# Mixture of experts on Trainium2: another order of TensorE's products within a pair of tiles

## The chip, the cores and the metric

The kernel runs on one core of a Trainium2 chip. Its time is that of the whole program on the device, in microseconds (us). Within the core, five engines run their own instruction streams and wait for each other through semaphores: TensorE (PE in the rows, with its weight loads as PEld), VectorE (DVE), ScalarE (ACT), GpSimd (POOL) and SyncE (SP). TensorE's clock is granted in levels, written as a share of full speed: 1.00 is 2.4 GHz, 0.50 is 1.2 GHz.

## The reference, cut to what matters

The program runs a graph network, a mixer of four layers, a dense graph layer, a mixture of experts, a second graph layer and a slice attention on 6250 nodes of 256 numbers, in float32. The change touches the mixture of experts alone. `x` there is the layer-normalised node array, and its result is added to the node array.

```python
def _shared_mlp(x, W1, b1, W2, b2, W3, b3):        # 256 -> 256 -> 128 -> 256
    h = jax.nn.relu(x @ W1 + b1)
    h = jax.nn.relu(h @ W2 + b2)
    return h @ W3 + b3

def _experts_mlp(x, eW1, eb1, eW2, eb2, eW3, eb3): # 4 experts, 256 -> 128 -> 64 -> 256
    h = jax.nn.relu(jnp.einsum('baf,efh->ebah', x, eW1) + eb1[:, None, None, :])
    h = jax.nn.relu(jnp.einsum('ebah,ehg->ebag', h, eW2) + eb2[:, None, None, :])
    o = jnp.einsum('ebag,ego->ebao', h, eW3) + eb3[:, None, None, :]
    return jnp.moveaxis(o, 0, -1)
...
```

A gate (256 -> 4, softmax) picks the two best experts of each node; a second softmax of the gates, kept for these two and divided by its sum, weighs the experts' outputs, and the shared network's output is added.

## The kernel before, in words

The 6250 nodes lie in SBUF as 50 tiles of 125, and the stage (`experts`, from L1601) works on 25 pairs of tiles, 250 nodes at a time. Each engine has its own loop over the pairs, made by the helper `pairs` (L59): `main(p)` for pair p, and ahead of it in the same turn `ahead(p + 1)` and on DVE `early(p + 2)`. What is in the program's order on an engine is what that engine runs; nothing plans it. Most of the loop is in a device loop of two pairs a turn, and the last three pairs are written out.

TensorE does for each pair, in this order before the change:

- `turn_pair` (L285) of the *next* pair: four transposes ("turns") of the normalised tiles h into the bank `psT`; ACT copies them to `hT` (`affine_evacuate`, L296), once the output products of the pair before are done.
- `sW1`: 2 blocks of the shared first layer, then `eW1`: 4 blocks, one for each expert. A block (`blk`) is written to one of three PSUM banks of a ring, 128 x 250; ACT reads it out with a Relu into `hid`. In float32 a product is two passes of TensorE, so a block with two halves of the contraction is four rows in the trace.
- `logits_of`: the gates' logits of the *next* pair, products with 4 moving columns, into the bank `gate`. DVE then works out the weights of the experts (`gates`, 15 steps, with two exponentials on ACT in between) and leaves them in `w5`, whose fifth column is 1.
- turns of the weights `w5` of this pair into the bank of the output `o` (5 rows); ACT copies them to `w5T`.
- `S2`: the shared second layer; `E2`: the experts' second layer, 2 blocks, with two experts side by side in each.
- `spread`: two products of `w5T` (5 rows of contraction) with a constant, which spread each weight over the 64 rows of its expert. DVE multiplies E2's `hid` with it: `gated`.
- the output products into `o`, for each of the two tiles: `sW3` with the shared `hid`, `b3` with `w5T` (5 rows), `eW3` with `gated` (two products). TensorE waits for `gated` (semaphore `scaled`) in front of all of them. DVE adds `o` to the node array and makes the statistics.

DVE's order in a pair is: normalise pair p + 2, `gated` of pair p, `gates` of pair p + 1, add and statistics of pair p. ACT's order is: copy hT of the next pair, six Relus, copy `w5T`, three Relus, the two exponentials of the next pair's gates.

Of the kernel before, what the change touches and what calls it, by code (L numbers as in the profile page):

```python
# [21 lines left out]
HALVES = D // 128  # L22
TP = 125
NT = NODES // TP
PAIRS = NT // 2
PT = 2 * TP
# [1566 lines left out]
EXPERTS, TOP = 4, 2  # L1593
# [7 lines left out]
def experts(nc, G):  # L1601
# [3 lines left out]
    S1, E1, S2, E2, BLOCKS, BANKS = 0, 2, 6, 7, 9, 3  # L1605
    sems = dict(weights=0, const=0, gate_read=1, blk=0, blk_done=BANKS, gate_ps=0, gate=0, gate_exp=0, gate_w=0, w_turned=2, w_sb=1,
                spread=0, scaled=0, o=2, x_done=2, **hT_sems())
    with phase(nc, "moe", sems) as (block, s, sb, ps):
# [7 lines left out]
        h, hT = sb("h", [TP, 2, 2, D]), sb("hT", [128, 2, HALVES, PT])  # L1616
# [100 lines left out]
        @block.scalar  # L1717
        def _(act):
            act.wait_ge(s["weights"], 16 * LOADS_N)

            def relu(p, n):
                act.wait_ge(s["blk"], BLOCKS * p + n + 1)
                act.activation(hid[:, n, :], ring[:, n % BANKS, 0:PT], ACT.Relu, bias=bias[:, n:n + 1]
                               ).then_inc(s["blk_done"], 1)

            def main(p, b):
                for n in range(E1 + EXPERTS):
                    relu(p, n)
                act.wait_ge(s["w_turned"], p + 3)
                act.copy(w5T[:], o[0:EXPERTS + 1, b, 0:PT]).then_inc(s["w_sb"], 1)  # L1730
                for n in range(S2, BLOCKS):
                    relu(p, n)
                if not isinstance(p, int) or p + 1 < PAIRS:
                    exponentials(p + 1)

            def exponentials(p):
                act.wait_ge(s["gate_w"], 2 * p + 1)
                act.activation(ge[:], d[:], ACT.Exp).then_inc(s["gate_exp"], 1)
                act.wait_ge(s["gate_w"], 2 * p + 2)
                act.activation(ge[:], g[:], ACT.Exp).then_inc(s["gate_exp"], 1)  # L1740

            def ahead(p, b):
                affine_evacuate(act, s, psT, hT, None, None, p, b, (s["o"], p + 1))
                if isinstance(p, int) and p == 0:
                    exponentials(0)
            pairs(act, main, ahead)

        @block.tensor
        def _(pe):
# [12 lines left out]
            def main(p, b):  # L1762
                x = [hT[:, b, c, :] for c in range(HALVES)]

                def blk(n, products):
                    pe.wait_ge(s["blk_done"], BLOCKS * p + n + 1)
                    for lo, hi, k, last_k, w, r in products:
                        mm = pe.matmul(ring[lo:hi, n % BANKS, 0:PT], w, r, start=(k == 0), stop=(k == last_k))
                    mm.then_inc(s["blk"], 1)
                for n in range(2):  # L1770
                    blk(S1 + n, [(0, 128, c, 1, sW1[:, c, n * 128:(n + 1) * 128], x[c]) for c in range(HALVES)])
                for e in range(EXPERTS):
                    blk(E1 + e, [(0, 128, c, 1, eW1[:, e, c, :], x[c]) for c in range(HALVES)])
                if not isinstance(p, int) or p + 1 < PAIRS:
                    logits_of(p + 1, 1 - b)
                pe.wait_ge(s["gate"], 15 * p + 15)
                pe.wait_ge(s["x_done"], p + 1)
                pe.wait_ge(s["w_sb"], p + 1)
                for t in range(2):
                    mm = pe.transpose(o[0:EXPERTS + 1, b, t * TP:(t + 1) * TP], w5[:, b, t, :],  # L1780
                                      G["ident"][0:TP, 0:TP])
                mm.then_inc(s["w_turned"], 1)
                blk(S2, [(0, 128, c, 1, sW2[:, c, :], hid[:, S1 + c, :]) for c in range(HALVES)])
                pe.wait_ge(s["blk_done"], BLOCKS * p + 6 + BANKS)
                for r in range(2):
                    blk(E2 + r, [(64 * k, 64 * k + 64, 0, 0, eW2[:, 2 * r + k, :], hid[:, E1 + 2 * r + k, :]) for k in range(2)])
                pe.wait_ge(s["w_sb"], p + 2)
                for r in range(2):
                    mm = pe.matmul(spread[:, 0, r * PT:(r + 1) * PT], sel[:, r].rearrange("k e g -> k (e g)"), w5T[:],
                                   start=True, stop=True)  # L1790
                mm.then_inc(s["spread"], 1)
                pe.wait_ge(s["scaled"], p + 1)
                for t in range(2):
                    cols = slice(t * TP, (t + 1) * TP)
                    for k, (l, r) in enumerate(((hid[:, S2, cols], sW3[:]), (w5T[:, cols], b3[:]),
                                                (gated[:, 0, cols], eW3[:, 0, :]), (gated[:, 1, cols], eW3[:, 1, :]))):
                        mm = pe.matmul(o[0:TP, b, t * D:(t + 1) * D], l, r, start=(k == 0), stop=(k == 3))
                mm.then_inc(s["o"], 1)
            def ahead(p, b):
                turn_pair(pe, G, s, h, psT, p, b)  # L1800
                if isinstance(p, int) and p == 0:
                    logits_of(0, 0)
            pairs(pe, main, ahead)


MW = 128
# [982 lines left out]
```

## Time and profile before

| | us |
|---|---|
| median of three runs | 7091.6 (7086.9 to 7094.9) |
| profiled execution | 7077.8 |
| span of its trace | 7076.1 |
| mean granted TensorE clock over the span | 0.904 |
| busy: PE / DVE / POOL / ACT | 5435.8 / 3882.4 / 3876.2 / 2032.0 |

The experts' stage lies at about 3760 to 4220 us of the span. A share of busy time is an average over stages with different limits, so the stage is read by itself: by the rows of one product that comes once in a pair, by the view that gives each engine's busy time and the granted clock in a stretch, and by the instructions in order of time. In the timeline a row may stand for several instructions in a row (x8), its first number is the start of the first of them, its second the time to the end of the last. Ends of matmuls include a latency, so lengths of pieces are best taken as differences of starts.

### The profile page before, as it was taken

Reading aid. Unit: us, or ns where it says so; the run is one execution under the profiler, and the core shown is the slowest. Engines: PE = TensorE matmul, PEld = TensorE weight load, DVE = VectorE, ACT = ScalarE, POOL = GpSimd, SP = SyncE. Lnnn points to the kernel's source line nnn. Section 1 sums busy time; section 2 is a strip of 40 time slices with the busy share of each in tenths; the row PEclk is TensorE's granted clock in tenths of the full one; section 3 lists DMA queues with packets and bytes.
Section 4 is the critical chain, followed back from the end, with each engine's and each line's share of the span. In section 5 each row is a group of like instructions: output and inputs, shape, how many; then the busy total and the mean of one; then the engine's idle time right before and its main releaser. Section 6 shows DMA issues by size and latency. Waiting matters only on the chain. (4 is left out here: it accounts for less than half of the span.)

```text
span 7076.1 us, 116678 instructions
## 1 busy us (share of the span) xinstructions
PE 5435.8 (77%) x22570; PEld 4028.4 (57%) x22571; DVE 3882.4 (55%) x11957; ACT 2032.0 (29%) x4762; POOL 3876.2 (55%) x3584
## 2 busy tenths in 40 slices
PE   0367899699987999799768989777777437777898
PEld 0256777577766777588655658544444223334556
DVE  3464555455554555444353324677777477777563
ACT  0143444444453444433212321222222110000221
POOL 0345777277755777277630000477777418888542
PEclk9898999899998999899887779888788659999898
DMA  4344666366644665266530001699999715553001
GB/s 142 73 98 87 112 114 111 69 114 112 117 91 86 113 114 110 62 110 110 89 119 19 0 5 63 201 312 312 313 311 309 200 48 166 165 165 105 7 0 41
DMA packets 500043, 866.14 MB, mean 122 GB/s; under 512 B 71357, under 2 KB 346196, under 8 KB 499016
## 3 DMA queue, kind: packets, MB, share of 16 engines
q0 software_dynamic: 222912, 450.13, 30.7%
q1 hardware_dynamic: 277032, 414.86, 18.5%
q8 instruction: 42, 0.69, 0.0%
q14 instruction: 57, 0.47, 0.0%
HBM read 579.51 MB, written 285.27 MB: 122 GB/s over the span
## 5 line engine op out<-in xcount | busy, mean ns | idle before, releaser
L2004 POOL DMA_INDIRECT scores_rows<-kv_d,scores_idx x848 | 833.9, 983 | 1013.1 <-ACT scores_idx L1201 755.9
L1450 POOL DMA_INDIRECT edge_sums<-both_e_comb,both_e_sidx x600 | 956.9, 1595 | 306.5 <-issue 160.1
L2054 PE MATMUL scores_qe_ps<-Q,scores_hotT 125*128 x1696 | 719.6, 515 | 280.3 <-DVE scores_prod L2067 241.3
L1436 POOL DMA_INDIRECT both_e_rows<-xn_d,both_e_didx x600 | 602.3, 1004 | 524.8 <-DVE both_e_didx L1399 289.3
L1243 POOL TENSOR_TENSOR sum_wr<-sum_rows,MK_SC 128x264 f32<-128x264 f32 x848 | 601.8, 720 | 306.1 <-DMA sum_rows<-v_steps_d 213.4
L1256 PE MATMUL sum_sums_ps<-sum_wr,sum_hot 128*125 128x264 f32 x1696 | 551.4, 423 | 159.0 <-POOL sum_wr L1243 97.5
L2054 PEld LDWEIGHTS scores_qe_ps<-Q,scores_hotT 125*128 125x128 f32 x1696 | 323.1, 237 | 488.5 <-issue 471.5
L816 PE MATMUL both_hid_ps<-both_hbT,m_W 128*128 128x250 f32 x2400 | 569.7, 380 | 6.7 <-ACT both_hbT L724 6.6
L838 PE MATMUL both_ff_ps<-m_W,both_gelu 128*125 128x256 f32 x2400 | 567.3, 379 | 0.4
L1478 PE MATMUL both_e_bank_ps<-both_e_rows,both_e_same 128*128 128x257 f32 x1200 | 382.4, 400 | 176.4 <-ACT both_e_comb L1489 174.4
L1256 PEld LDWEIGHTS sum_sums_ps<-sum_wr,sum_hot 128*125 128x125 f32 x1696 | 251.7, 186 | 458.5 <-POOL sum_wr L1243 361.8
L1489 ACT COPY both_e_comb<-both_e_bank_ps 128x257 f32<-128x257 f32 x600 | 223.3, 372 | 964.0 <-DMA edge_sums<-both_e_comb,both_e_sidx 912.5
L838 PEld LDWEIGHTS both_ff_ps<-m_W,both_gelu 128*125 128x125 f32 x2400 | 450.2, 188 | 68.8 <-ACT both_gelu L748 1.6
L816 PEld LDWEIGHTS both_hid_ps<-both_hbT,m_W 128*128 128x128 f32 x2400 | 450.6, 193 | 63.2 <-ACT both_hbT L724 8.5
L2067 DVE TENSOR_TENSOR scores_prod<-scores_rows,scores_qe_ps 128x256 f32<-128x256 f32 x848 | 356.0, 420 | 160.0 <-DMA scores_rows<-kv_d,scores_idx 126.5
L1269 DVE TENSOR_TENSOR acc<-acc,sum_sums_ps 125x264 f32 x848 | 362.3, 427 | 139.5 <-PE sum_sums_ps L1256 90.0
L2024 ACT COPY scores_hotT<-scores_turned_ps 125x128 f32<-125x128 f32 x848 | 225.6, 266 | 649.7 <-PE scores_qe_ps L2054 639.1
L1478 PEld LDWEIGHTS both_e_bank_ps<-both_e_rows,both_e_same 128*128 128x128 f32 x1200 | 202.7, 189 | 301.7 <-issue 286.6
L2073 DVE TENSOR_REDUCE scores_part<-scores_prod 128x8 f32<-128x256 f32 x848 | 349.5, 412 | 0.1
L1424 DVE TENSOR_TENSOR both_e_sidx<-both_e_tmp,src_all 128x8 int32<-128x8 f32 x75 | 12.6, 168 | 564.9 <-DMA edge_sums<-both_e_comb,both_e_sidx 564.6
L748 ACT ACTIVATE both_gelu<-both_hid_ps,m_b 128x250 f32<-128x250 f32 x600 | 271.7, 472 | 106.4 <-PE both_hid_ps L816 103.5
L2041 PE MATMUL scores_turned_ps<-ident,scores_hot 128*125 128x128 f32 x850 | 289.1, 340 | 9.8 <-DVE scores_hot L1194 9.6
(624 smaller groups left out, 10782.4 us busy)
## 6 DMA issues: line engine op xcount, KB each, us to landing
v_steps_d<-scores_rows SPq DMA_DIRECT2D x212, 528.0 KB
sum_rows<-v_steps_d SPq DMA_DIRECT2D x212, 528.0 KB, 3.5
both_e_srow<-src_tiles SPq DMA_DIRECT2D x75, 512.0 KB, 3.8
both_qin<-q_d SPq DMA_DIRECT2D x75, 250.0 KB
q_d<-both_q SPq DMA_DIRECT2D x75, 250.0 KB
scores_rows<-kv_d,scores_idx POOLq DMA_INDIRECT x848
edge_sums<-e_zero POOLq DMA_DIRECT2D x8, 1606.2 KB, 26.1
kv_d<-proj_kv SPq DMA_DIRECT2D x25, 507.8 KB
```

What stands on the lines that cost most here:

```text
L816: last = pe.matmul(hid[:, n % 2, 0:PT], M["W1"][:, c, n * 128:(n + 1) * 128], hbT[:, b, c, :], start=(c == 0), stop=(c == HALVES - 1))
L838: last = pe.matmul(bank_ff[0:TP, 0, t * D:(t + 1) * D], gelu[:, n, t * TP:(t + 1) * TP], M["W2"][:, n, :], start=(n == 0), stop=(n == bloc ...
L1243: pool.tensor_tensor(heads(wr[:, slot, :]), heads(rows[:, u // LOAD, u % LOAD, :]), w.unsqueeze(2).to_broadcast([EP, H1, HEAD + 1]), ALU.m ...
L1256: pe.matmul(sums[0:TP, slot, 0:VW], hot[:, u, :], wr[:, slot, :], start=True, stop=True).then_inc(s["summed"], 1)
L1269: v.tensor_tensor(a, a, sums[0:TP, u % SUM_SLOTS, 0:VW], ALU.add).then_inc(s["added"], 1)
L1436: pool.indirect_dma_start(self.rows[:, u, 0:D], None, self.G["xn_d"], bass.IndirectOffsetOnAxis(ap=self.didx[:, b, u:u + 1], axis=0)).then ...
L1450: pool.indirect_dma_start(self.acc[u % REPLICAS], bass.IndirectOffsetOnAxis(ap=self.sidx[:, b, u:u + 1], axis=0), self.comb[:, u % self.sl ...
L1478: pe.matmul(self.bank[:, 0, 0:D + 1], self.same[:, b, u, :], self.rows[:, u, :], start=True, stop=True).then_inc(s["e_mm"], 1)
L2004: pool.indirect_dma_start(rows[:, u, :], None, kv_d, bass.IndirectOffsetOnAxis(ap=idx[:, u // 4, u % 4:u % 4 + 1], axis=0)).then_inc(ring[ ...
L2054: pe.matmul(qe[:, u % 4, 0:D], hotT[:, u % 2, :], tile_of(Q, n[u % 4]), start=True, stop=True).then_inc(s["q_ps"], 1)
L2067: v.tensor_tensor(prod[:, u % 2, :], rows[:, u, 0:D], qe[:, u % 4, 0:D], ALU.mult).then_inc(s["prod"], 1)
L2073: v.tensor_reduce(part[:, u % 4, :], prod[:, u % 2, :].rearrange("p (h e) -> p h e", e=HEAD), X_AXIS, ALU.add).then_inc(s["part"], 1)
```

## The change

Only the programs of TensorE and ACT within `experts` change. On TensorE:

- the gates' logits of the next pair are put between the shared and the expert blocks;
- the turns of the weights are put between the second and the third expert;
- the spread is put ahead of E2, behind S2;
- the turns of a pair come two pairs ahead instead of one, and stand between E2 and the output products of pair p;
- the wait for `gated` stands in front of the first `eW3` product instead of the first `sW3` product, which now waits for its Relu (S2) alone.

On ACT the copy of `w5T` comes after four Relus instead of six, and the copy of hT (now of pair p + 2, once the six first-layer blocks of pair p are done) stands behind the last Relu, ahead of the two exponentials. The first two pairs are turned and copied before the loop. DVE's and SP's programs stay as they are.

```diff
@@ scalar
-                for n in range(E1 + EXPERTS):
+                for n in range(E1 + 2):
                     relu(p, n)
                 act.wait_ge(s["w_turned"], p + 3)
                 act.copy(w5T[:], o[0:EXPERTS + 1, b, 0:PT]).then_inc(s["w_sb"], 1)
-                for n in range(S2, BLOCKS):
+                for n in range(E1 + 2, BLOCKS):
                     relu(p, n)
+                if not isinstance(p, int) or p + 2 < PAIRS:
+                    affine_evacuate(act, s, psT, hT, None, None, p + 2, b, (s["blk"], BLOCKS * p + E1 + EXPERTS))
                 if not isinstance(p, int) or p + 1 < PAIRS:
                     exponentials(p + 1)
...
@@ tensor
-                for e in range(EXPERTS):
-                    blk(E1 + e, [(0, 128, c, 1, eW1[:, e, c, :], x[c]) for c in range(HALVES)])
                 if not isinstance(p, int) or p + 1 < PAIRS:
                     logits_of(p + 1, 1 - b)
+                for e in range(2):
+                    blk(E1 + e, [(0, 128, c, 1, eW1[:, e, c, :], x[c]) for c in range(HALVES)])
...
                 mm.then_inc(s["w_turned"], 1)
+                for e in range(2, EXPERTS):
+                    blk(E1 + e, [(0, 128, c, 1, eW1[:, e, c, :], x[c]) for c in range(HALVES)])
                 blk(S2, [(0, 128, c, 1, sW2[:, c, :], hid[:, S1 + c, :]) for c in range(HALVES)])
-                pe.wait_ge(s["blk_done"], BLOCKS * p + 6 + BANKS)
-                for r in range(2):
-                    blk(E2 + r, ...)
                 pe.wait_ge(s["w_sb"], p + 2)
                 for r in range(2):
                     mm = pe.matmul(spread[:, 0, r * PT:(r + 1) * PT], sel[:, r].rearrange("k e g -> k (e g)"), w5T[:],
                                    start=True, stop=True)
                 mm.then_inc(s["spread"], 1)
-                pe.wait_ge(s["scaled"], p + 1)
+                pe.wait_ge(s["blk_done"], BLOCKS * p + 6 + BANKS)
+                for r in range(2):
+                    blk(E2 + r, ...)
+                if not isinstance(p, int) or p + 2 < PAIRS:
+                    turn_pair(pe, G, s, h, psT, p + 2, b)
                 for t in range(2):
...
+                        if t == 0 and k == 0:
+                            pe.wait_ge(s["blk_done"], BLOCKS * p + S2 + 1 + BANKS)
+                        if t == 0 and k == 2:
+                            pe.wait_ge(s["scaled"], p + 1)
                         mm = pe.matmul(o[0:TP, b, t * D:(t + 1) * D], l, r, start=(k == 0), stop=(k == 3))
```

What stands in a row on TensorE before the change, from the third expert block of a pair to its spread (`moe_gate` are the logits, `ident,moe_w` the turns of the weights, `moe_hid,moe_sW` is S2, `moe_hid,moe_eW` is E2):

```order
L1766 REGISTER_ALU
L1768 MATMUL moe_ring_ps<-moe_hT,moe_eW 128x250 x2
L1754 REGISTER_ALU
L1758 MATMUL moe_gate_ps<-moe_gW,moe_hT 125x4 x4
L1776 ISA
L1780 MATMUL moe_o_ps<-ident,moe_w 5x125 x2
L1766 REGISTER_ALU
L1768 MATMUL moe_ring_ps<-moe_hid,moe_sW 128x250 x2
L1784 REGISTER_ALU
L1766 REGISTER_ALU
L1768 MATMUL moe_ring_ps<-moe_hid,moe_eW 64x250 x4
L1789 MATMUL moe_spread_ps<-moe_w5T,moe_sel 128x250 x2
```

And after it, from the last shared block to the third expert block:

```order
L1773 MATMUL moe_ring_ps<-moe_hT,moe_sW 128x250 x2
L1759 REGISTER_ALU
L1760 REGISTER_ALU
L1763 MATMUL moe_gate_ps<-moe_gW,moe_hT 125x4 x4
L1771 REGISTER_ALU
L1773 MATMUL moe_ring_ps<-moe_hT,moe_eW 128x250 x2
L1771 REGISTER_ALU
L1773 MATMUL moe_ring_ps<-moe_hT,moe_eW 128x250 x2
L1781 ISA
L1782 REGISTER_ALU
L1785 MATMUL moe_o_ps<-ident,moe_w 5x125 x2
L1771 REGISTER_ALU
```

The gates stand right behind the shared blocks, and two expert blocks lie between them and the turns of the weights.

The second place on TensorE is the end of a pair. Before, from the spread to the turns of the next pair (L291, `moe_psT`):

```order
L1789 MATMUL moe_spread_ps<-moe_w5T,moe_sel 128x250 x2
L1797 MATMUL moe_o_ps<-moe_sW,moe_hid 125x256
L1797 MATMUL moe_o_ps<-moe_b,moe_w5T 125x256
L1797 MATMUL moe_o_ps<-moe_eW,moe_gated 125x256 x2
L1797 MATMUL moe_o_ps<-moe_sW,moe_hid 125x256
L1797 MATMUL moe_o_ps<-moe_b,moe_w5T 125x256
L1797 MATMUL moe_o_ps<-moe_eW,moe_gated 125x256 x2
L287 ISA
L291 MATMUL moe_psT_ps<-ident,moe_h 128x125 x4
```

After, from S2 to the first tile's outputs:

```order
L1773 MATMUL moe_ring_ps<-moe_hid,moe_sW 128x250 x2
L1793 MATMUL moe_spread_ps<-moe_w5T,moe_sel 128x250 x2
L1796 REGISTER_ALU
L1771 REGISTER_ALU
L1773 MATMUL moe_ring_ps<-moe_hid,moe_eW 64x250 x4
L287 ISA
L291 MATMUL moe_psT_ps<-ident,moe_h 128x125 x4
L1806 REGISTER_ALU
L1809 MATMUL moe_o_ps<-moe_sW,moe_hid 125x256
L1809 MATMUL moe_o_ps<-moe_b,moe_w5T 125x256
L1809 MATMUL moe_o_ps<-moe_eW,moe_gated 125x256 x2
```

The spread has gone ahead of E2, and the turns stand between E2 and the outputs.

On ACT, behind the last Relu of a pair, stand before the change the two exponentials, and then the copy of hT of the next pair:

```order
L1723 ACTIVATE moe_hid<-moe_ring_ps,moe_bias 128x250
L1737 ISA
L1738 ACTIVATE moe_ge<-moe_d 125x8
L1739 REGISTER_ALU
L1740 ACTIVATE moe_ge<-moe_g 125x8
L298 REGISTER_ALU
L303 COPY moe_hT<-moe_psT_ps 128x250 x2
```

After it:

```order
L1723 ACTIVATE moe_hid<-moe_ring_ps,moe_bias 128x250
L298 REGISTER_ALU
L303 COPY moe_hT<-moe_psT_ps 128x250 x2
L1727 ISA
L1728 ACTIVATE moe_ge<-moe_d 125x8
L1729 REGISTER_ALU
L1730 ACTIVATE moe_ge<-moe_g 125x8
```

The copy of hT is of the pair two ahead and has changed places with the exponentials.

## Rows read from the trace of the kernel before

**Rows 1.** The first line of the profile.

```profile
span 7076.1 us, 116678 instructions
```

**Rows 2.** The product gated over the run; then the stretch, engines' busy us, clock, DMA.

```profile
L1706 DVE TENSOR_TENSOR moe_gated<-moe_hid,moe_spread_ps x25: 674/675/676, 3777.3 to 4212.9; 128x500 f32<-128x500 f32 x25
...
3777.30:4212.90 435.60, 415.02 (x1668) 298.96 (x1668) 135.84 (x572) 133.45 (x334) 0.00 (x0) 0.80 0.00 0
```

**Rows 3.** Waits between 3777.3 and 4212.9: us in total, times, longest.

```profile
PE moe_o_ps L1797 <- DVE moe_gated L1706: 20.7, 24, 0.9
```

**Rows 4.** Stretches of one microsecond: PE, PEld, DVE, ACT, POOL busy, clock.

```profile
3981.00:3982.00 1.00, 1.00 (x4) 0.82 (x3) 0.86 (x6) 0.00 (x0) 0.00 (x0) 0.56 0.00 0
...
3988.00:3989.00 1.00, 1.00 (x7) 0.89 (x6) 0.84 (x3) 0.47 (x1) 0.00 (x0) 1.00 0.00 0
```

**Rows 5.** The last pair: its stretch with the clock, then its timeline.

```profile
4202.90:4220.00 17.10, 14.50 (x65) 10.08 (x64) 3.55 (x7) 4.42 (x10) 0.00 (x0) 1.00 0.00 0
...
4206.27 3.54 PE L1768 MATMUL moe_ring_ps<-moe_hT,moe_eW 128*128 128x250 f32 x16
...
4209.65 0.38 PE L1780 MATMUL moe_o_ps<-ident,moe_w 125*5 125x125 f32 x2
...
4209.87 1.01 PE L1768 MATMUL moe_ring_ps<-moe_hid,moe_sW 128*128 128x250 f32 x4
...
4210.81 1.06 PE L1768 MATMUL moe_ring_ps<-moe_hid,moe_eW 128*64 128x250 f32 x8
4210.92 1.47 ACT L1723 ACTIVATE moe_hid<-moe_ring_ps,moe_bias 128x250 f32<-128x250 f32 x3 [0.36 <-PE moe_ring_ps L1768]
...
4211.80 1.10 PE L1789 MATMUL moe_spread_ps<-moe_w5T,moe_sel 5*128 5x250 f32 x4
4212.95 0.67 DVE L1706 TENSOR_TENSOR moe_gated<-moe_hid,moe_spread_ps 128x500 f32<-128x500 f32 x1 [6.50 <-PE moe_spread_ps L1789]
...
4213.68 0.70 PE L1797 MATMUL moe_o_ps<-moe_sW,moe_hid 128*125 128x256 f32 x2 [0.77 <-DVE moe_gated L1706]
...
4214.92 1.13 PE L1797 MATMUL moe_o_ps<-moe_eW,moe_gated 128*125 128x256 f32 x4
...
4215.89 0.59 PE L1797 MATMUL moe_o_ps<-moe_sW,moe_hid 128*125 128x256 f32 x2
...
4217.04 1.13 PE L1797 MATMUL moe_o_ps<-moe_eW,moe_gated 128*125 128x256 f32 x4
```

**Rows 6.** The mixer's stage: a stretch with its clock, and two rows of PE's timeline.

```profile
700.00:1200.00 500.00, 449.33 (x2102) 368.11 (x2100) 274.91 (x1065) 226.44 (x471) 375.60 (x290) 1.00 0.62 114
...
912.48 1.89 PE L838 MATMUL both_ff_ps<-m_W,both_gelu 128*125 128x256 f32 x8
915.13 0.67 PE L1478 MATMUL both_e_bank_ps<-both_e_rows,both_e_same 128*128 128x257 f32 x2 [0.77 <-ACT both_e_comb L1489]
```

**Rows 7.** Timeline of a pair in the middle of the stage.

```profile
3996.72 0.68 DVE L1706 TENSOR_TENSOR moe_gated<-moe_hid,moe_spread_ps 128x500 f32<-128x500 f32 x1 [7.56 <-PE moe_spread_ps L1789]
...
4001.29 0.17 DVE L1700 TENSOR_TENSOR moe_w<-moe_d,moe_z 125x8 f32<-125x8 f32 x1
...
4004.99 1.04 PE L291 MATMUL moe_psT_ps<-ident,moe_h 125*128 125x125 f32 x4
...
4005.44 0.69 DVE L992 TENSOR_TENSOR X<-X,moe_o_ps 125x512 f32 x1 [3.98 <-PE moe_o_ps L1797]
...
4005.83 3.14 PE L1768 MATMUL moe_ring_ps<-moe_hT,moe_sW 128*128 128x250 f32 x8
4006.07 0.64 ACT L303 COPY moe_hT<-moe_psT_ps 128x250 f32<-128x250 f32 x2 [5.41 <-PE moe_psT_ps L291]
...
4007.15 0.72 DVE L281 TENSOR_SCALAR moe_h<-X,rstd,shift 125x256 f32 x2
...
4012.19 0.93 PE L1758 MATMUL moe_gate_ps<-moe_gW,moe_hT 128*125 128x4 f32 x8
...
4012.98 0.37 PE L1780 MATMUL moe_o_ps<-ident,moe_w 125*5 125x125 f32 x2
```

## What the change was predicted to do

> **What bounds the kernel now.** I read the page's first line and its times, then the stretch of the changed stage, its waits and its timeline. The span is 7076.1 us [rows 1], and the profiled execution took 7077.8 us; the median of the runs shown is 7091.6 us, 13.8 us more. The change is inside one stage, so I read that stage alone. The row of the product `gated` gives its length: 25 of them, the first at 3777.3, the last at 4212.9 us, so 24 periods in 435.6 us, 18.15 us for a pair [rows 2]. The view by stretches over the same 435.6 us shows what fills them: PE is busy 415.0 us, DVE 135.8, ACT 133.5, and no DMA moves [rows 2]. TensorE bounds the stage. It has two faults. It waits once in each pair, in front of the first output product, for DVE's `gated`: 20.7 us over 24 pairs, 0.9 us each [rows 3]. And its mean granted clock is 0.80 [rows 2]: of the two levels 1.0 (2.4 GHz) and 0.5 (1.2 GHz) it spends 40% of the stage at the lower.
>
> The rows of single microseconds say where the clock falls [rows 4]: 0.56 in the microsecond from 3981, soon behind a wait, and 1.00 again from 3988, when the outputs, the turns and most shared products of the next pair have run. Ahead of each fall lie, in one piece, the gates (4 columns), the turns of the weights (5 rows), the spread (5 rows) and the wait, with only two short dense blocks among them; then come output products of which every fourth has 5 rows. The last pair is the counter-example: it has no gates ahead of its wait, and the clock is 1.00 from before its shared products to its end [rows 5]. Another stage shows that waits of this size alone do not pull the clock down: there TensorE waits 0.77 us behind eight dense passes of 1.89 us, and the clock is 1.00 over 500 us although PE is busy only 449 [rows 6].
>
> **A pair at full clock, before.** The last pair gives most pieces from the differences of its starts [rows 5]: sixteen expert passes 3.38 us (4206.27 to 4209.65), so the eight shared ones 1.69; turns of weights 0.22; S2 0.94; E2 0.99; four spread passes as long as the four of S2, 0.94; output products 2.21 for the first tile (4213.68 to 4215.89) and 1.15 + 0.97 = 2.12 for the second (1.15 to its last four passes at 4217.04, and 0.97 for these, as the same four take in the first tile, 4214.92 to 4215.89), together 4.33. Gates 0.79 (4012.19 to 4012.98); the four turns of the normalised pair took 0.84 us at clock 0.50 (4004.99 to 4005.83), so 0.42 at full [rows 7]. Sum: 3.38 + 1.69 + 0.22 + 0.94 + 0.99 + 0.94 + 4.33 + 0.79 + 0.42 = 13.70 us. From the first spread pass to the first output product are 1.88 us, 0.94 of them a gap. 13.70 + 0.94 = 14.64; the measured 18.15 x 0.80 = 14.5. So the account closes: about 1 us is wait, 3.5 us is the low clock.
>
> **The change, part by part.** No product, copy or DMA is added or removed, and POOL and SP have nothing to do here.
>
> 1. *Spread ahead of E2; turns, shared and bias products ahead of the wait.* DVE's `gated` now waits last for the two Relus on E2. Before: E2 ends at about 4211.8, the three Relus end at 4210.92 + 1.47 = 4212.39, `gated` starts at once after the spread and takes 0.67 [rows 5]. After: E2 ends at T, Relus at T + 0.6, `gated` starts 0.15 later and ends at T + 1.4, TensorE could go at T + 1.5. It has by then the turns (0.42), one shared product and the one with 5 rows (1.24 together, 4213.68 to 4214.92), 1.66 us. So the wait goes; its value lies between 0 and, if a switch of operands costs less than I read, 0.3 us a pair. I take 0.05. Should the cover go, up to the old 0.9 comes back.
>
> 2. *Gates between the shared and the expert blocks, weights' turns between the second and third expert.* The gates only move. The turns of the weights need w of this pair, which DVE finishes 4.7 us after `gated` starts (3996.72 to 4001.29 + 0.17) [rows 7]. In the new order they come 0.7 + 0.97 + 2.12 + 1.69 + 0.79 + 1.69 = 8.0 us after it: 3.3 us of cover. Cost 0.
>
> 3. *Turns of the pair two ahead, and their evacuation before the exponentials on ACT.* Behind the two hT copies (0.64 us) [rows 7] stand the exponentials, behind these the Relus of the next pair. The copies follow the last Relu and end at about T + 1.3, before `gated` ends, and what the exponentials need comes behind `gated`: nothing is delayed. The second exponential lies ahead of w on DVE's chain, so it ends under 4.7 us after `gated` starts; the next pair's first block is ready 0.7 + 0.97 + 2.12 + 0.85 = 4.6 after it. Cost 0, and with three ring banks one late Relu would still be hidden. DVE must normalise pair p+3 before its turns: adding, statistics and normalising take 2.4 us (4005.44 to 4007.15 + 0.72) behind w, so end some 7.2 us after `gated` starts; the turns come at 13. Cost 0.
>
> 4. *The clock.* The thin pieces now lie singly: 1.69 dense, gates 0.79, 1.69 dense, turns 0.22, 2.6 dense, spread 0.94, E2 dense, turns 0.42, then outputs. The longest piece without dense columns is 1 us; before, gates to the end of the wait were 0.79 + 0.22 + 0.94 + 0.99 + 1.88 = 4.8 us with 1.9 dense in them. The nearest rows are [rows 6], where gaps of that length between dense blocks leave 1.00, and the last pair [rows 5]. I take 1.00 from the first pairs on. Bounds: 1.00 above, and below 0.70, less than the 0.80 of now, since a dense run is cut too (D below).
>
> The Trainium skill, TensorE: Matmul & The Clock Gate, Part 4, says a transpose does not count as activity for the gate; by it the turns lengthen the thin piece between E2 and the outputs by 0.42 us. No row here shows whether they count; it raises my chance of a partly low clock a little.
>
> **Sum.** New period 13.70 + 0.05 = 13.75 us. 24 x (18.15 - 13.75) = 105.6 us. Ends: the last pair saves its wait, the first about 0.4: 1.3 together. 107 us off: 7077.8 - 107 = 6971 for a profiled execution, and 7091.6 - 107 = 6985 for the median.
>
> **Rivals.**
> A, the forecast: clock 1.00, wait gone, 6985 us, chance 0.76.
> B: the clock falls in some pairs, mean 0.90, above all in the outputs, which keep their 5-row passes. For it: at 0.50 these products do not lift the clock [rows 4]. Period 13.75 / 0.90 = 15.3, 69 us off, 7023 us. Chance 0.09.
> C: only the wait goes and the clock's share stays 0.80. Period 13.75 / 0.80 = 17.2, 23 us off, 7069 us. Against it are [rows 5, 6]. Chance 0.07. The Trainium skill's same page, in Why this matters for your kernels, ties a fall to idle gaps between bursts, longer than any here; by that rule an order could not mend it. The trace has the falls with waits of 0.9 us, so here it disagrees.
> D, slower: what lifts the clock is the unbroken dense run of sW1 and eW1, 5.1 us at full and twice that at half, and the new order cuts it into pieces with gates and turns between. Then it rises later, or never. It decides at mean clock 13.75 / 18.15 = 0.76; at 0.70 the period is 19.6, +36 us, 7128 us; at 0.50 throughout it is 27.5, +224 us. Against it: the rise at 3988 comes within the shared products, before the long expert run [rows 4], and in the new order these eight passes still stand in one piece. Chance 0.04.
> E: the order as written is what TensorE runs, but a new wait of some 4 us a pair (for w, or for hT behind the exponentials) takes the place: 7080 to 7100 us. Against it are the 3.3 us and 6 us of cover. Chance 0.04, half of it slower.
>
> **Numbers.** A alone: between no wait and shorter switches (6973) and 0.3 us of wait (6991), and runs of a kernel lie within 4 us of their median; 6970 to 6998. To take in part of B the range goes to 7012. Under 0.2%, 14 us, a measurement of this kernel tells nothing. Faster: A, B and C, 0.92, and a little of E; same 0.03; slower D and part of E, 0.05.
>
> **What would show it.** The row of `gated`: 24 periods in about 330 us. Granted clock over it 1.00; 0.9 or less is B, 0.80 C, below 0.76 D. In the list of waits the one of the output products for `gated` gone or under 0.3 us. A wait of the weights' turns on DVE, or of the ring products on ACT, would be E. If the period is 13.7 and the time still does not fall by 100 us, another stage gave it back, which would make the prediction wrong.

## The result, and the profile after

| | before | after |
|---|---|---|
| median, us | 7090.0 (7086.9 to 7094.9) | 6976.9 (6972.8 to 6983.0) |
| profiled execution | 7077.8 | 6980.1 |
| span of its trace | 7076.1 | 6978.4 |
| mean granted clock over the span | 0.904 | 0.915 |

The change makes the kernel faster by 1.55%: the ratio is 0.9845, with a 95% interval of 0.9831 to 0.9859. The forecast was 6985 us, range 6970 to 7012, reckoned from a median of three runs, 7091.6 us; a fourth brought it to 7090.0. Timed again, beside the last of the experiments, the changed kernel took 6980.3 us and the one before 7079.7 (ratio 0.9852, 0.9834 to 0.9871), so the gain lies between 99 and 113 us by medians.

The rows of `gated` and of the stage's stretch answer to [rows 2]; in the stretch the columns are its length, the busy us of PE, PEld, DVE, ACT and POOL, the granted clock, and the DMAs' share and GB/s. This is the changed kernel.

```profile
L1706 DVE TENSOR_TENSOR moe_gated<-moe_hid,moe_spread_ps x25: 674/676/676, 3794.2 to 4125.5; 128x500 f32<-128x500 f32 x25
...
3794.20:4125.50 331.30, 331.20 (x1668) 247.83 (x1666) 135.88 (x573) 130.77 (x334) 0.00 (x0) 1.00 0.00 0
```

24 periods in 331.3 us are 13.80 us a pair, 18.15 before. TensorE is busy for 331.2 of 331.3 us, and the clock is 1.00 all through. DVE's and ACT's work in it is the same as before, to 3 us. In the list of waits between 3770 and 4105 us the row of [rows 3], an output product that waits for `gated`, is gone from PE. What is left is a weight load (waited for, us in total, times, longest):

```profile
PEld moe_o_ps L1809 <- DVE moe_gated L1706: 7.7, 23, 0.3
```

A pair in TensorE's timeline of the changed kernel, to be read beside [rows 5] and [rows 7]:

```profile
3992.14 1.85 PE L1773 MATMUL moe_ring_ps<-moe_hT,moe_sW 128*128 128x250 f32 x8
3993.83 0.93 PE L1763 MATMUL moe_gate_ps<-moe_gW,moe_hT 128*125 128x4 f32 x8
3994.62 1.94 PE L1773 MATMUL moe_ring_ps<-moe_hT,moe_eW 128*128 128x250 f32 x8
3996.39 0.38 PE L1785 MATMUL moe_o_ps<-ident,moe_w 125*5 125x125 f32 x2
3996.61 1.86 PE L1773 MATMUL moe_ring_ps<-moe_hT,moe_eW 128*128 128x250 f32 x8
3998.30 1.01 PE L1773 MATMUL moe_ring_ps<-moe_hid,moe_sW 128*128 128x250 f32 x4
3999.24 1.11 PE L1793 MATMUL moe_spread_ps<-moe_w5T,moe_sel 5*128 5x250 f32 x4
4000.28 1.06 PE L1773 MATMUL moe_ring_ps<-moe_hid,moe_eW 128*64 128x250 f32 x8
4001.27 0.65 PE L291 MATMUL moe_psT_ps<-ident,moe_h 125*128 125x125 f32 x4
4001.75 0.60 PE L1809 MATMUL moe_o_ps<-moe_sW,moe_hid 128*125 128x256 f32 x2
4002.28 0.69 PE L1809 MATMUL moe_o_ps<-moe_b,moe_w5T 5*125 5x256 f32 x2
4002.90 1.13 PE L1809 MATMUL moe_o_ps<-moe_eW,moe_gated 128*125 128x256 f32 x4
4003.87 0.59 PE L1809 MATMUL moe_o_ps<-moe_sW,moe_hid 128*125 128x256 f32 x2
...
4005.98 1.85 PE L1773 MATMUL moe_ring_ps<-moe_hT,moe_sW 128*128 128x250 f32 x8
...
4010.24 0.38 PE L1785 MATMUL moe_o_ps<-ident,moe_w 125*5 125x125 f32 x2
```

Each start follows from the one before without a gap; from one first shared product to the next are 13.84 us. (The mean of 24 is lower, since the last pairs have no turns or gates left to do for a next one; the last period is 12.76 us.) And on DVE and ACT of the same pair:

```profile
4001.89 0.67 DVE L1706 TENSOR_TENSOR moe_gated<-moe_hid,moe_spread_ps 128x500 f32<-128x500 f32 x1 [6.49 <-ACT moe_hid L1723]
4001.95 0.64 ACT L303 COPY moe_hT<-moe_psT_ps 128x250 f32<-128x250 f32 x2
...
4006.47 0.17 DVE L1700 TENSOR_TENSOR moe_w<-moe_d,moe_z 125x8 f32<-125x8 f32 x1
```

`gated` now waits for the Relu of E2 on ACT and no more for the spread. It ends at 4002.56, and the first eW3 product starts at 4002.90.

Outside these 24 periods the trace gives some of it back. The start of the stage became longer: from the first turns (3775.8) to the first `gated` (3794.2) are 18.4 us, before 15.1 (3762.2 to 3777.3). The two stretches differ in their clock, 0.76 before (first row) and 0.65 in the changed kernel (second row):

```profile
3762.20:3777.30 15.10, 14.18 (x66) 11.54 (x66) 4.14 (x22) 7.31 (x17) 0.00 (x0) 0.76 0.01 2
...
3775.80:3794.20 18.40, 17.53 (x71) 14.20 (x72) 4.14 (x22) 7.25 (x17) 0.00 (x0) 0.65 0.00 1
```

At the stage's end, from the last `gated` (4125.48) to the last addition (4129.49) are 4.0 us, before 5.25. So the stage gains 104.3 - 3.3 + 1.2 = 102.2 us. The profiled executions differ by 97.7: the stages ahead of this one took 13.6 us more, those behind it 9.0 less, and neither is touched by the change.

### The profile page after: what moved, and what is told of

Read it like the earlier page. It is cut to its first block and busy times, and to the rows that moved or that the text cites. A ratio compares the mean times of both kernels' runs of the same rounds, so it can differ in the third digit from the quotient of the medians.

```text
span 6978.4 us, 116671 instructions
## 1 busy us (share of the span) xinstructions
PE 5356.7 (77%) x22570; PEld 3985.8 (57%) x22571; DVE 3881.0 (56%) x11957; ACT 2028.8 (29%) x4762; POOL 3875.5 (56%) x3584
```

## The experiments

Eleven runs were made: ten other kernels, and the changed kernel again. For each, the row of its stretch gives the period (its length by 24) and the clock. A thin pass is one with few rows or few columns, such as the spread's with 5 rows or the gates' with 4 columns; a dense one has nearly all of both. The times of the kernel before beside them were 7072.9 us (the first four runs below), 7079.7 (the spread alone ahead of E2, and the last two) and 7082.6, a single run (the other four).

### The wait alone

The kernel before, with the wait moved in front of the first eW3 product:

```diff
-                pe.wait_ge(s["scaled"], p + 1)
...
+                        if t == 0 and k == 0:
+                            pe.wait_ge(s["blk_done"], BLOCKS * p + S2 + 1 + BANKS)
+                        if t == 0 and k == 2:
+                            pe.wait_ge(s["scaled"], p + 1)
```

> The order of before, with one thing of the change: TensorE waits for `gated` in front of the first eW3 product instead of the first sW3 product. The shared and the 5-row product, 1.24 us, cover the 0.94 us of the gap. Theory G (thin pieces gathered in one run pull the clock down, so the interleaving is what brings it back): the run of gates, turns of weights, S2, E2, spread stays as it is, so the clock of the stage stays near 0.80 and only the wait goes: period 13.75 / 0.80 = 17.2 us, 20 to 25 us off the time of before. Theory W (the wait is what tips a run that is thin already; without it the clock holds): clock 1.00, period 13.8 us, the same time as the whole change, 105 to 110 us off. I lean to W, 6 to 4, since the last pair of before, without gates but with its wait, held 1.00, so that the run is not far from holding.

```profile
L1706 DVE TENSOR_TENSOR moe_gated<-moe_hid,moe_spread_ps x25: 674/674/676, 3774.6 to 4104.7; 128x500 f32<-128x500 f32 x25
...
3774.60:4104.70 330.10, 330.10 (x1669) 248.36 (x1670) 135.74 (x573) 133.27 (x334) 0.00 (x0) 1.00 0.00 0
```

Period 13.75 us, clock 1.00. The time is 6973.8 us against 7072.9, ratio 0.9863 (0.9842 to 0.9883), the whole gain. These few lines do all that the change does. Theory G falls for this kernel: gates, turns of weights, S2, E2 and spread stand in one run as before, and the clock holds.

### The gates alone

The kernel before, with `logits_of(p + 1, 1 - b)` between the shared and the expert blocks:

```diff
+                if not isinstance(p, int) or p + 1 < PAIRS:
+                    logits_of(p + 1, 1 - b)
                 for e in range(EXPERTS):
                     blk(E1 + e, ...)
-                if not isinstance(p, int) or p + 1 < PAIRS:
-                    logits_of(p + 1, 1 - b)
```

> The order of before, with the gates' logits put between the shared and the expert blocks and nothing else; the wait for `gated` stays in front of the outputs. Theory G: the thin run loses 0.79 us of 4.8, the clock rises in part, to 0.90 or more, period 16.2 us or less. Theory W: gates are not what matters, the clock stays 0.80 and the period 18.1 us. A third view (the dense run of 5.1 us is what lifts the clock, and the gates cut it): clock below 0.80, period above 18.2 us.

```profile
3793.40:4229.50 436.10, 415.46 (x1668) 297.39 (x1668) 135.74 (x572) 130.77 (x334) 0.00 (x0) 0.80 0.00 0
...
PE moe_o_ps L1797 <- DVE moe_gated L1706: 20.7, 24, 0.9
```

Period 18.17 us, clock 0.80, 20.7 us of wait: in nothing different from before. With the wait there, taking 0.79 us of gates out of the run does not help; nor does cutting the dense run hurt.

### The wait put back into the changed kernel

```diff
                         if t == 0 and k == 0:
                             pe.wait_ge(s["blk_done"], BLOCKS * p + S2 + 1 + BANKS)
-                        if t == 0 and k == 2:
                             pe.wait_ge(s["scaled"], p + 1)
```

> The changed kernel with the wait for `gated` put back in front of the first sW3 product; all else interleaved as in the change. The turns cover 0.5 us, so about 0.95 us of wait come back in each pair. Theory G: the clock stays 1.00, period 13.8 + 0.95 = 14.75 us, 23 us more than the changed kernel. Theory W: with a wait of the old size the clock falls in some or all pairs: 0.8 to 0.95, period 15.5 to 18 us.

```profile
L1706 DVE TENSOR_TENSOR moe_gated<-moe_hid,moe_spread_ps x25: 674/675/676, 3775.3 to 4136.5; 128x500 f32<-128x500 f32 x25
...
3775.30:4136.50 361.20, 340.79 (x1665) 251.15 (x1664) 135.77 (x572) 130.76 (x334) 0.00 (x0) 0.99 0.00 0
...
PE moe_o_ps L1808 <- DVE moe_gated L1706: 19.8, 24, 1.4
```

Period 15.05 us, clock 0.99. The wait is as large as before (19.8 us in all), and the clock bears it. So theory W in its plain form falls too: a wait of this size pulls the clock down in the old order and hardly in the new.

The 0.99 is no small loss in every pair. Over the first 23 periods, 14.88 us each, the clock is 1.00; it falls once, in the last period, which takes 19.0 us:

```profile
3775.30:4117.50 342.20, 323.29 (x1607) 239.27 (x1606) 130.73 (x550) 125.93 (x322) 0.00 (x0) 1.00 0.00 0
4117.50:4136.50 19.00, 17.50 (x58) 11.89 (x58) 5.04 (x22) 4.84 (x12) 0.00 (x0) 0.73 0.00 1
...
4118.40 1.07 PE L1808 MATMUL moe_o_ps<-moe_sW,moe_hid 128*125 128x256 f32 x2 [1.44 <-DVE moe_gated L1706]
```

The last two pairs have no turns of a later pair to do. E2 alone stands between spread and wait there, and the wait is 1.44 us instead of 0.80.

### Gates and turns of the weights put back

The changed kernel, with these two behind the fourth expert block again, and ACT's copy of `w5T` behind six Relus:

```diff
+                for e in range(EXPERTS):
+                    blk(E1 + e, ...)
                 if not isinstance(p, int) or p + 1 < PAIRS:
                     logits_of(p + 1, 1 - b)
-                for e in range(2):
-                    blk(E1 + e, ...)
...
-                for e in range(2, EXPERTS):
-                    blk(E1 + e, ...)
```

> The changed kernel with the gates' logits and the turns of the weights put back behind the fourth expert block (on ACT the copy of w5T behind six Relus again). The spread stays ahead of E2 and the wait stays covered. Theory G: gates, turns, S2, spread are together again, the clock falls in part, 0.85 to 0.95, period 14.5 to 16 us. Theory W: no wait, so the clock stays 1.00 and the period 13.8 us.

```profile
3785.40:4114.60 329.20, 329.10 (x1668) 248.09 (x1666) 135.71 (x572) 133.29 (x334) 0.00 (x0) 1.00 0.00 0
```

Period 13.72 us, clock 1.00: 0.09 us a pair less than the changed kernel. The half of the change that gives it its name, gates and weights' turns between dense blocks, is worth nothing here.

### Both put back

The two edits above together, so that of the change only the spread ahead of E2 and the turns behind E2 are left, with the wait in its old place.

> The changed kernel with both undone: the wait for `gated` in front of the first sW3 product, and gates and turns of weights behind the fourth expert block. What is left of the change is the spread ahead of E2 and the turns behind E2. If these two are what let the clock bear the wait (E2 and the turns then stand, dense, between the thin run and the wait): clock 0.95 to 1.00, period about 15 us, as with the wait alone put back. If the gates between the dense blocks were what did it: clock about 0.80, period 17.5 to 18.5 us.

```profile
3796.50:4155.70 359.20, 338.75 (x1665) 251.52 (x1664) 135.93 (x572) 133.49 (x334) 0.00 (x0) 0.99 0.00 0
3796.50:4136.80 340.30, 321.25 (x1607) 239.56 (x1606) 130.95 (x551) 128.65 (x322) 0.00 (x0) 1.00 0.00 0
...
PE moe_o_ps L1806 <- DVE moe_gated L1706: 19.8, 24, 1.4
```

359.2 us are 14.97 us a period, clock 0.99; again it is 1.00 over the first 23 periods (second row) and falls in the last. What lets the clock bear the wait is therefore the other half: E2 and the turns between the spread and the wait. Which of the two does it, this run does not say.

### The spread alone ahead of E2

The kernel before with spread and E2 exchanged; the turns stay at the head of the pair.

```diff
-                pe.wait_ge(s["blk_done"], BLOCKS * p + 6 + BANKS)
-                for r in range(2):
-                    blk(E2 + r, ...)
                 pe.wait_ge(s["w_sb"], p + 2)
                 for r in range(2):
                     mm = pe.matmul(spread[:, 0, r * PT:(r + 1) * PT], ...)
                 mm.then_inc(s["spread"], 1)
+                pe.wait_ge(s["blk_done"], BLOCKS * p + 6 + BANKS)
+                for r in range(2):
+                    blk(E2 + r, ...)
                 pe.wait_ge(s["scaled"], p + 1)
```

> The order of before with the spread put ahead of E2 and nothing else: the turns stay at the head of the pair, the wait in front of all outputs. `gated` now waits for the Relus of E2, so the wait grows to 1.4 to 1.5 us (before 0.9). If E2 between spread and wait is what lets the clock bear the wait: clock 0.95 to 1.00, period about 15.1 us. If the turns behind E2 are needed as well, or if only the sum of wait and thin work counts: the sum is as long as before and 0.5 us longer, clock 0.80 or below, period 18 to 20 us, slower than before by up to 40 us. I hold the second for likelier.

```profile
L1706 DVE TENSOR_TENSOR moe_gated<-moe_hid,moe_spread_ps x25: 674/674/676, 3771.4 to 4180.9; 128x500 f32<-128x500 f32 x25
...
3771.40:4180.90 409.50, 378.58 (x1668) 275.90 (x1668) 135.74 (x573) 133.27 (x334) 0.00 (x0) 0.88 0.00 0
3826.40:3871.90 45.50, 41.62 (x210) 31.20 (x210) 17.21 (x73) 16.75 (x42) 0.00 (x0) 1.00 0.00 0
...
PE moe_o_ps L1797 <- DVE moe_gated L1706: 30.8, 24, 1.4
```

Period 17.06 us, clock 0.88, and 7037.3 us against 7079.7 in one run: faster than before, not slower as I held likelier. Neither expectation met the mean, which is a mix: twelve of the 24 periods take 15.2 us, as the first had it (the second row has three of them, with the clock at 1.00), the others 16.8 to 20.0. The wait grew to 1.28 us a pair, and still the clock is higher than before, so what stands between the thin passes and the wait counts as well as their lengths. With a wait of this length E2 alone between them is not enough for 1.00; whether it would be with a wait of 0.8 us was not tried.

### Passes of 5 rows, without a wait

The changed kernel with the spread issued three times:

```diff
-                for r in range(2):
+                for r in (0, 1) * 3:
                     mm = pe.matmul(spread[:, 0, r * PT:(r + 1) * PT], ...)
```

> The changed kernel with the spread's products issued three times (the same values written again): 8 more passes of 5 rows, 8 x 0.211 = 1.7 us of TensorE work a pair, without any wait. Theory N (the clock counts only work on many rows; passes of 5 rows are to it what a wait is): the clock falls, to 0.65 to 0.85, period 18 to 21 us. Theory I (the clock falls only for idle time, as the Trainium skill's page TensorE: Matmul & The Clock Gate has it in Why this matters for your kernels): TensorE is never idle here, clock 1.00, period 13.8 + 1.7 = 15.5 us.

```profile
3781.60:4219.40 437.80, 437.70 (x1859) 318.96 (x1857) 135.98 (x572) 131.27 (x335) 0.00 (x0) 0.84 0.00 0
```

TensorE is busy for 437.7 of 437.8 us, and its clock is 0.84; the period is 18.24 us. There is no idle time, and the clock falls all the same, with 12 spread passes of 5 rows in a pair where the changed kernel has 4 and holds 1.00. The Trainium skill, TensorE: Matmul & The Clock Gate, Why this matters for your kernels, ties a fall to idle gaps between bursts of matmuls. TensorE has no such gap here, so by that rule the period would be 15.5 us; the measurement decides against it.

### Transposes

The changed kernel with the four turns between E2 and the outputs issued five times:

```diff
                 if not isinstance(p, int) or p + 2 < PAIRS:
+                    pe.wait_ge(s["h_ready"], 2 * (p + 2) + 2)
+                    pe.wait_ge(s["hT_ready"], p + 3)
+                    for _ in range(4):
+                        for c in range(HALVES):
+                            for t in range(2):
+                                pe.transpose(psT[:, 0, c * 250 + t * TP:c * 250 + (t + 1) * TP],
+                                             h[:, b, t, c * 128:(c + 1) * 128], G["ident"][0:TP, 0:TP])
                     turn_pair(pe, G, s, h, psT, p + 2, b)
```

> The changed kernel with the four turns between E2 and the outputs issued five times: 16 more transposes of 125 rows, 16 x 0.107 = 1.7 us of TensorE work a pair, as much as three spreads add. If a transpose does not count as activity (the Trainium skill's page TensorE: Matmul & The Clock Gate, Part 4), the clock falls as with the three spreads, 0.65 to 0.85, period 18 to 21 us. If transposes of 125 rows count like products, clock 1.00, period 15.5 us; I hold this for likelier, 8 to 2, since the low stretches of the kernel before held few turns and those next to the outputs did not delay the rise.

```profile
3794.20:4164.70 370.50, 370.40 (x2036) 287.29 (x2033) 135.94 (x573) 128.25 (x334) 0.00 (x0) 1.00 0.00 0
```

Period 15.44 us, clock 1.00. The same 1.7 us of TensorE's time that pulled the clock to 0.84 as 5-row passes leave it at 1.00 as transposes of 125 rows in float32. So these transposes do not act on the clock as 5-row passes do. (They stand behind E2, the added spread passes ahead of it, so the two runs differ in place as well.) The Trainium skill, TensorE: Matmul & The Clock Gate, Part 4, says that the full clock does not engage for a transpose, since it does not count as busy in the same way. With 20 of them in a pair the clock of this trace stays at 1.00, so it does not bear this out.

### A wait of the old size in the new place

The changed kernel with two more products on DVE, into tiles that nobody reads, ahead of `gated`:

```diff
+                for junk in (junk_a, junk_b):
+                    v.tensor_tensor(junk[:], hid[:, E2:E2 + 2, :],
+                                    spread[:, 0, 0:2 * PT].rearrange("p (r t) -> p r t", r=2), ALU.mult)
                 v.tensor_tensor(gated[:], ...
```

> The changed kernel with two more products like `gated` on DVE ahead of it (into tiles nobody reads): `gated` ends 1.35 us later, so TensorE waits some 1.3 us in each pair, in front of the first eW3 product, more than the 0.9 us of before. Theory G+ (interleaving lets the clock bear a wait): clock 0.95 to 1.00, period 15.1 to 15.8 us. Theory W (a wait of this size is what pulls the clock down, wherever the thin pieces are): clock 0.85 or less, period 17 us or more.

```profile
3793.10:4146.10 353.00, 332.29 (x1664) 247.85 (x1664) 164.09 (x622) 129.93 (x332) 0.00 (x0) 1.00 0.00 0
...
PE moe_o_ps L1813 <- DVE moe_gated L1710: 20.2, 24, 1.3
```

PE waits 20.2 us in all, as before [rows 3], yet the clock is 1.00 and the period 14.71 us, 0.91 more than without, nearly all of it the wait. Theory W falls here; G+ has the clock right, but its period is below the 15.1 us at which its range begins. I had expected 1.3 us of wait: the two products add 1.35 us, of which 0.4 were hidden by what stands ahead.

### A kernel from what the runs showed

The gates go between turns and outputs, where they cover the wait, the weights' turns behind the fourth expert, and the 5-row passes of the two tiles become neighbours:

```diff
                     turn_pair(pe, G, s, h, psT, p + 2, b)
+                if not isinstance(p, int) or p + 1 < PAIRS:
+                    logits_of(p + 1, 1 - b)
                 for t in range(2):
...
+                    for k, (l, r) in enumerate((shared, first, second, bias_row) if t == 0 else
+                                               (bias_row, shared, first, second)):
...
+                        if t == 0 and k == 1:
                             pe.wait_ge(s["scaled"], p + 1)
```

> A kernel that uses what the runs showed. The wait must be covered, the gates' place is free: gates go between the turns and the outputs, where 0.79 us of work cover the wait; turns of weights stand behind the fourth expert. Outputs of the first tile run sW3, eW3, eW3, b3 and of the second b3, sW3, eW3, eW3, so that the 5-row passes of both tiles are neighbours and two of four changes between 5 and 128 rows go. One tile's outputs take 2.11 us for 8 passes that take 1.71 in a dense run, so a pair of changes costs 0.40 us. Expected: period 13.8 - 0.4 = 13.4 us, clock 1.00, about 10 us less than the changed kernel. If the gates next to the spread and E2 make the stretch too thin: clock 0.8 to 0.95, period 14.2 to 16.8 us. If the wait stays by 0.3 us: 13.7, no gain.

```profile
3789.20:4112.00 322.80, 322.78 (x1675) 252.33 (x1673) 137.84 (x573) 130.76 (x334) 0.00 (x0) 1.00 0.00 0
```

And the changed kernel, run on the same chip beside it:

> The changed kernel itself, timed again beside the kernel before and the next one, since the time before moved between chips (7073 to 7090 us). Every theory: 100 to 113 us off the kernel before; period 13.8 us, clock 1.00.

```profile
3803.80:4135.10 331.30, 331.20 (x1668) 247.84 (x1666) 135.69 (x573) 130.79 (x335) 0.00 (x0) 1.00 0.00 0
```

13.45 us a period against 13.80: 8.5 us less over the stage. The outputs show where most of it comes from: the passes of each shape stand together, and only two changes between 128 and 5 rows are left.

```profile
4005.17 0.68 PE L1809 MATMUL moe_o_ps<-moe_sW,moe_hid 128*125 128x256 f32 x2
4005.68 1.03 PE L1809 MATMUL moe_o_ps<-moe_eW,moe_gated 128*125 128x256 f32 x4
4006.64 1.12 PE L1809 MATMUL moe_o_ps<-moe_b,moe_w5T 5*125 5x256 f32 x4
4007.70 0.70 PE L1809 MATMUL moe_o_ps<-moe_sW,moe_hid 128*125 128x256 f32 x2
4008.23 1.03 PE L1809 MATMUL moe_o_ps<-moe_eW,moe_gated 128*125 128x256 f32 x4
4009.09 1.22 PE L1773 MATMUL moe_ring_ps<-moe_hT,moe_sW 128*128 128x250 f32 x5
```

From the first output to the next pair are 3.92 us, in the changed kernel 4.23 (4001.75 to 4005.98). That is 0.31 of the 0.35 us a pair; the rest is within the 0.09 that putting gates and weights' turns back had gained. So two changes of shape fewer are worth 0.31 us, not the 0.40 expected. Of whole runs it is 6971.1 us (ratio to before 0.9840, 0.9822 to 0.9857) against 6980.3 (0.9852, 0.9834 to 0.9871): the medians differ by 9.2 us, as the trace says, but the intervals overlap, so that it beats the changed kernel is shown by its stage and not by its time. It beats the kernel before.

### All periods together

| kernel | wait on PE, us a pair | between spread and wait | clock | period | time, us |
|---|---|---|---|---|---|
| before | 0.86 | nothing | 0.80 | 18.15 | 7090.0 |
| gates alone | 0.86 | nothing | 0.80 | 18.17 | 7089.4 |
| spread alone ahead | 1.28 | E2 | 0.88 | 17.06 | 7037.3 |
| wait put back | 0.83 | E2, turns | 0.99 | 15.05 | 7000.2 |
| both put back | 0.83 | E2, turns | 0.99 | 14.97 | 7021.8 |
| `gated` x3 | 0.84 | E2, turns, sW3, b3 | 1.00 | 14.71 | 6996.4 |
| wait alone | 0 | | 1.00 | 13.75 | 6973.8 |
| gates put back | 0 | | 1.00 | 13.72 | 6969.4 |
| changed kernel | 0 | | 1.00 | 13.80 | 6976.9 |
| fewer changes of shape | 0 | | 1.00 | 13.45 | 6971.1 |
| turns x5 | 0 | | 1.00 | 15.44 | 7024.6 |
| spread x3 | 0 | | 0.84 | 18.24 | 7075.2 |

The two rows with 0.99 hold 1.00 over 23 periods and fall in the last, where there are no turns. The 0.88 is a mix of pairs at 1.00 and pairs with a fall.

The times are of different chips and most are single runs; they move by 10 to 20 us for reasons outside the stage (both kernels with the wait put back have nearly one period and differ by 22 us), so the periods carry the verdicts.

## Why the prediction was right, and where it was not

The number came out: 6976.9 us for 6985, a period of 13.80 for 13.75, clock 1.00, inside the range for A alone. Its steps:

- **The account of a pair at full clock** held. Of 13.70 us the spread took 1.04 instead of 0.94 (3999.24 to 4000.28), the turns 0.48 instead of 0.42 (4001.27 to 4001.75) and the first tile's outputs 2.12 instead of 2.21 (4001.75 to 4003.87). The account gives 13.70 + 0.10 + 0.06 - 0.09 = 13.77 with these. The spread's 0.94 was taken from S2 and never measured, as a gap follows the spread before the change. It is not its new place that costs the 0.10: moving the wait alone leaves the spread where it was, and it takes 1.04 there too (3994.30 to 3995.34).

```profile
3994.30 1.11 PE L1789 MATMUL moe_spread_ps<-moe_w5T,moe_sel 5*128 5x250 f32 x4
3995.34 0.70 PE L1800 MATMUL moe_o_ps<-moe_sW,moe_hid 128*125 128x256 f32 x2
```

- **Step 1, the wait goes**: right, PE has no such row any more. The margin was thin: `gated` ended 0.34 us before the eW3 product, and the load behind it still waited 0.3 us.
- **Step 2, weights' turns are covered**: right. w ends 4.75 us after `gated` starts (4001.89 to 4006.64), as said, and the turns come at 4010.24, 8.35 after, said 8.0.
- **Step 3, ACT and DVE hide the rest**: right; in the same list TensorE waits for no Relu, no copy and no normalised tile once the pairs run.
- **Step 4, the clock**: its value was right, its cause was not. I put the return of the clock to the thin pieces lying singly, and treated the wait as a second fault, worth 0.9 us a pair by itself. The runs have it otherwise, and that the number came out all the same is luck: the change happened to hold the one part that brings the clock back. Moving the wait alone gives clock 1.00 and the whole gain; moving the gates alone gives nothing; putting gates and weights' turns back costs nothing. In the old order the wait was worth 4.4 us a pair, 0.9 itself and 3.5 through the clock. What the interleaving has to do with it is only that E2 and turns behind the spread let the clock bear a wait (1.00 in 23 periods of 24), and in the changed kernel there is no wait to bear. Rival C, that the wait goes and the clock stays at 0.80, had the same mistake in it: even in the old order the clock came to 1.00 once the wait was gone.
- **The evidence I misread** was the last pair [rows 5]. It has its wait of 0.77 us and held 1.00; I read from it that the gates matter. The run of the gates alone, with the wait and without gates in that run, has clock 0.80 over 24 pairs; one pair was too few to carry a cause. The mixer's stage [rows 6] was read rightly: waits behind dense blocks are borne there, and the wait put back behind E2 and the turns agrees.
- **The ends** were mis-sized: I had 1.3 us saved at both, and it was 1.2 saved at the end and 3.3 lost at the start, where the clock stays low for longer: the second gates and the first two expert blocks, at 1.00 before, still run at 0.50. So the stage gained 102 us, not 107. The new order is not enough to explain the late rise. With the wait put back, the instructions up to the first `gated` are the same, and yet the stretch from the first turns took 15.6 us with a clock of 0.77. The cause stays open.

```profile
3759.70:3775.30 15.60, 14.71 (x70) 11.94 (x70) 4.15 (x22) 7.25 (x17) 0.00 (x0) 0.77 0.00 1
```

- **Rival D** did not come in the periods: the gates between the dense blocks left the clock as it was, at 0.80 (the gates alone) or at 1.00. The late rise at the start of the stage is of its kind, and whether the cut dense run has a part in it is not shown.
- **The sign** of 100 us lies at its edge: the time fell by 113 us by the first medians, by 99 when timed again, and by 98 between the profiled executions.
- **Two details of the working** do not hold. In the pair of [rows 4] the clock is back when two or three of the eight shared passes have run, not most of them: the eight take 2.18 us (3986.97 to 3989.15) where 1.69 is the time at 1.00. And the 6973 us at the lower end of the range stands without a sum.

What stays open: how much of the difference between the order before, with its clock of 0.80, and the order with the wait put back, which holds 1.00 while there are turns to do, is E2's and how much the turns'. The table says that with more dense work between the thin passes and the wait the clock was higher, and that more thin passes alone can lower it; the runs do not give a law from which the 0.88 of the spread alone could be worked out.

## What to carry to other kernels

Where TensorE's granted clock is below 1.00 in a stage that is bound by TensorE, look for the one place at which a wait stands right behind passes with few rows, and cover that wait first, with products that are ready; here it was a matter of a few lines, and worth five times the wait itself. A new order whose parts are all plausible should be tried part by part: here the moved wait alone did as much as the whole. And two changes of shape fewer between neighbouring passes took 0.31 us off a pair, so passes of a few rows are best put side by side.

## What the runs showed of the hardware

- The clock can fall without idle time: with 12 spread passes of 5 rows a pair TensorE was busy for 437.7 of 437.8 us at clock 0.84.
- The clock held with 20 float32 transposes of 125 rows in a pair, at 1.00.
- About 20 us of waits over 24 pairs went with clock 0.80 right behind the spread, 0.99 behind E2 and the turns (1.00 in the 23 periods with a wait of 0.8 to 0.9 us, one fall behind a wait of 1.44 us and no turns), and 1.00 behind a shared and a bias product more.
- The rise at the start of the stage moved by several us between two traces with the same instructions up to there: mean clock 0.65 over 18.4 us in one, 0.77 over 15.6 us in the other.
